# Moving the second layer's value and key products into the experts' blocks, and giving the experts' output two PSUM banks

## The chip, the cores and the metric

The kernel runs on one core of one Trainium2 chip. The metric is the device time of one execution in microseconds (us); lower is better.

## What is computed

The reference is a two-layer block with gates. x is (16, 128, 128): 16 tiles of 128 rows and 128 channels. ctx is (16, 77, 96). Everything is float32.

```python
x = x + tanh(g_xattn[0]) * attention0(layernorm(x), ctx)      # 16 heads of width 8, with biases and wo
x = x + tanh(g_ffn[0])   * experts(layernorm(x))              # 8 experts, 2 per row: silu(x w1a) * (x w1b), then w2
x = x + tanh(g_xattn[1]) * attention1(layernorm(x), ctx)      # keys and values: ctx @ Wkv.T, row mask
x = x + tanh(g_ffn[1])   * channel_mix(layernorm(x))          # mixes each row with the row before it
```

The routed layer sends each of the 2048 rows to its two best experts and adds both results, weighted by the softmax of the router's logits.

## The kernel before, in words

The five engines run from queues written out by hand; they meet at semaphores. The parts follow one another:

- **Setup.** ctx is transposed to `yT_sb`, and layer 0's keys and values are multiplied.
- **First attention** (`att0`): a pipeline over 16 tiles in slots t = 0 to 18. Beside it runs the routing: VectorE (DVE) picks the two experts of each row and works out its place in a table in DRAM, `expert_rows`, and GpSimd (POOL) scatters the normalised rows there, one indirect DMA for each tile and choice (L1077). The last 16 scatters are tiles 8 to 15, issued after the attention's last slot (`second_half`).
- **Last quarter of the routing** (`last_quarter`, L1187): in slot t = 18 TensorE (PE) turns the rest of the expert weights (L1536), multiplies the last logits and positions, and, between them, the "late products".
- **Late products** (`late_products`, L596): the second layer's values (n = 0 to 2, ten matmuls of 128 columns) and keys (n = 3 to 5, three matmuls of up to 462 columns), each group into one PSUM bank of `LATE_BANKS`. ScalarE (ACT) copies each group out (`late_copies`, L614), stores the values to DRAM (`store_second_values`, L628: two DMAs, 616 KB) and later loads them back in the layout of the attention with ten DMAs, 1.86 MB (`spread_second_values`, L634; the first of them waits for `v1_stored`). In the kernel before, n = 0 and 1 stand in slot t = 17, n = 2 to 5 in the last quarter, and the ten loads behind slots 4 to 13 of the experts.
- **Experts' blocks** (`experts`, L1491): 39 blocks of 128 rows, in slots s = -2 to 40. In slot s PE runs `inner(s)` (three matmuls, L1633 to L1635), `transpose_in(s+2)` (L1617), `outer(s-2)` (L1651) and `transpose_y(s-1)` (L1642). ACT runs `silu(s)`, `high(s+2)`, `gather(s-1)`. DVE runs `multiply(s)`, `low(s+2)`, `evict(s-2)`. SyncE (SP) loads block b+8 after it has stored block b; three output buffers `ob` (OBUF = 3) hold the stores, eight buffers `xblk` the loads. Blocks 0 to 8 hold only rows of tiles 0 to 7. Block 9 is the first that waits for the scatters of tiles 8 to 15 (`rows_scattered(sp, 1)`).
- The expert of a block is read from a packed word in SBUF (`value_load`, L1625), one word for eight blocks: before blocks 0, 8, 9, 17, 25 and 33, ahead of `inner`'s matmuls.
- `outer` writes one bank, `o_ps`; so `outer(b)` waits until `evict(b-1)` has read it (L1649).
- **Between blocks and second attention.** POOL, once blocks 0 to 22 are stored (`half_stored(pool, 0)`), gathers the rows back (L1740), two indirect DMAs for each tile. DVE adds them in `combine` in slots 29 to 40.
- **Second attention** (`att1`) and **channel mixing** end the kernel. In the second attention's first slots POOL also gathers tiles 8 to 15, the first of them once all 39 blocks are stored (`half_stored(pool, 1)`).

Of the kernel before, what the change touches and what calls it, by code (L numbers as in the profile page):

```python
# [14 lines left out]
P = 128  # L15
# [6 lines left out]
def flamingo_kernel(nc, x, ctx_768, mask_BxS_bk0, g_xattn, g_ffn, wq0, bq0, wk0, bk0, wv0, bv0, wo0, bo0,  # L22
# [18 lines left out]
    with ExitStack() as ctx:  # L41
# [937 lines left out]
        def routing():  # L979
# [127 lines left out]
            class Tensor:  # L1107
# [79 lines left out]
                def last_quarter(pe, turn):  # L1187
                    turn(pe, (4, 5))
                    pe.wait_ge(packed_ready, 1)
                    late_products(pe, 2)  # L1190
                    Tensor.positions(pe, QH)
                    Tensor.transpose_rows(pe, NQ - 1)
                    pe.wait_ge(late_read, 2)
                    turn(pe, (6, 7))
                    late_products(pe, 3)
                    Tensor.logits(pe, NQ - 1)
                    turn(pe, (8, 9))
                    late_products(pe, 4)
                    Tensor.positions(pe, NQ - 1)
                    turn(pe, (10, 11))  # L1200
                    late_products(pe, 5)

                def between(pe, s):
                    if s == -1:
                        Tensor.count(pe, 1)
                        pe.wait_ge(late_read, LATE)
                        keep_busy(pe, pbank(6), 2)
# [3 lines left out]
            class Vector:  # L1211
# [222 lines left out]
                def between(dve, s):  # L1434
# [4 lines left out]
                    if s == 5:  # L1439
                        Vector.words(dve, 1)  # L1440
# [33 lines left out]
            def words_ready(pe, h):  # L1474
                pe.wait_ge(packed_ready, h + 1)

            return dict(sync=sync, Pool=Pool, Tensor=Tensor, Vector=Vector, Scalar=Scalar,
                        table_rows_ready=table_rows_ready, rows_scattered=rows_scattered,
                        words_ready=words_ready)
# [11 lines left out]
        def experts(route):  # L1491
# [74 lines left out]
            o_ps = pbank(6)[:, 0:D]  # L1566
# [41 lines left out]
            def tensor(pe, between):  # L1608
# [10 lines left out]
                def inner(b):  # L1619
# [4 lines left out]
                    if j % PACK == 0:  # L1624
                        words[0] = pe.value_load(packed[0:1, h, j // PACK:j // PACK + 1],  # L1625
                                                 min_val=0, max_val=8 ** PACK - 1)
                    e = expert[b] = pe.snap((words[0] >> (3 * (j % PACK))) & (E - 1))
# [7 lines left out]
                    pe.matmul(h_ps(b), xbl[:, b % 2, :], wh, start=False, stop=True).then_inc(h_done, 1)  # L1635

# [8 lines left out]
                def outer(b):  # L1645
                    e = expert.pop(b)
                    pe.wait_ge(yT_ready, b + 1)
                    if b >= 1:
                        pe.wait_ge(o_ready, b)  # L1649
                    for i in range(2):  # L1650
                        mm = pe.matmul(o_ps, ybT[:, b % 2, P * i:P * i + P],  # L1651
# [5 lines left out]
                keep_busy(pe, pbank(7), 3)  # L1657
# [22 lines left out]
            def vector(dve, between):  # L1680
# [14 lines left out]
                def evict(b):  # L1695
# [3 lines left out]
                    dve.tensor_copy(ob[:, b % OBUF, :], o_ps).then_inc(o_ready, 1)  # L1699
# [13 lines left out]
            return dict(sync=sync, tensor=tensor, scalar=scalar, vector=vector, banks_read=banks_read,  # L1713
# [423 lines left out]
        with nc.Block() as block:  # L2137
# [19 lines left out]
            def _(pe):  # L2157
                def after0(pe, t):
# [5 lines left out]
                    if t == B + 1:  # L2164
                        late_products(pe, 0)
                    route["Tensor"].after_slot(pe, t)
                    if t == B + 1:
# [99 lines left out]
```

## Time and profile before

| | us |
|---|---|
| median of 3 runs (310.94 to 312.75) | 311.13 |
| profiled execution | 312.37 |
| its span, first to last instruction | 310.6 |

| engine | busy us | share of the span |
|---|---|---|
| PE | 275.1 | 89% |
| DVE | 230.5 | 74% |
| POOL | 189.1 | 61% |
| ACT | 155.0 | 50% |

The mean granted TensorE clock is 0.980 of full speed. The stages by the trace: the first attention ends near 117 us, the blocks run from 134 to 212 us, the second attention follows, and the channel mixing ends at 310.6 us. Times in rows count from the span's start. "PEld" is TensorE's weight load, "SPq", "ACTq" and "PEldq" are the queues that issue DMAs or registers' work, and "[x <-y]" behind a row is idle time of the engine before it and what ended it.

### The profile page before, as it was taken

The page shows a single profiled execution, that of the slowest core. Times are in us where ns is not written, and L with a number is a line of the kernel's source. Part 1 is how long each engine was busy: PE and PEld are TensorE (multiplying, and loading weights), DVE is VectorE, ACT ScalarE, POOL GpSimd, SP SyncE. Part 2 cuts the span into 40 slices and gives each one's busy share as a digit, 9 for nine tenths or more (in the row PEclk, how much of TensorE's full clock was granted, in tenths as well). Part 3 has the DMA queues.
Part 4 walks back from the last instruction along what each step waited for, and adds up shares of the span by engine and source line. Part 5 has one row for each costly group of instructions (what it writes and reads, how often), then busy time and mean ns, then how long its engine had stood idle before and what let it go on. Part 6 is the DMA issues. An engine that isn't in the chain of part 4 may idle for free.

```text
span 310.6 us, 8614 instructions
## 1 busy us (share of the span) xinstructions
PE 275.1 (89%) x2841; PEld 211.3 (68%) x2841; DVE 230.5 (74%) x734; ACT 155.0 (50%) x432; POOL 189.1 (61%) x341
## 2 busy tenths in 40 slices
PE   5796999999899989989299999997999997989993
PEld 4494667677677778757188777765666675667872
DVE  1744889988989989767145545777999998888984
ACT  3435445374465332665145555545557674576421
POOL 8466654745448775777101205777888889998511
PEclk9999999999999997999789999999999999999998
DMA  8990996000000010434545224431100010000012
GB/s 197 216 268 36 433 405 273 2 2 2 3 2 27 19 46 26 140 105 139 136 118 136 71 83 112 131 84 51 29 19 19 26 28 19 4 0 2 2 54 82
DMA packets 31188, 27.55 MB, mean 89 GB/s; under 512 B 4257, under 2 KB 29370, under 8 KB 30634
## 3 DMA queue, kind: packets, MB, share of 16 engines
q1 hardware_dynamic: 21874, 19.23, 19.5%
q0 software_dynamic: 2048, 4.20, 4.8%
q10 hardware_dynamic: 7224, 3.58, 4.7%
q8 instruction: 24, 0.39, 0.5%
q14 instruction: 18, 0.15, 0.2%
HBM read 11.82 MB, written 15.18 MB: 87 GB/s over the span
## 4 chain that ended last, share of the span: by engine, by line
PE 41%; POOL 23%; DVE 13%; issue 8%; ACT 3%; DMA 2%; ACTq 0%; DVEq 0%; POOLq 0%; SPq 0%
PE bank L364 6%; POOL expert_rows L1077 6%; PE scores_ps L1651 6%; PE scores_ps L380 5%; PE bank L340 4%; POOL back L1740 3%; PE bank L1633 3%; POOL kbd L235 3%; DVE mx L512 2%; PE bank L1635 2%; PE bank L1634 2%; POOL xs L309 2%; POOL tmp L303 2%; PE bank L1642 2%; POOL xrn L1909 2%
## 5 line engine op out<-in xcount | busy, mean ns | idle before, releaser
L455 ACT ACTIVATE pT<-bank 128x512 f32<-128x512 f32 (+1 forms) x96 | 47.1, 531 | 36.1 <-PE bank L340 36.1
L512 DVE TENSOR_REDUCE mx<-scores_ps 128x8 f32<-128x616 f32 x64 | 47.8, 787 | 7.0 <-PE scores_ps L380 7.0
L551 DVE TENSOR_TENSOR pr<-scores_ps,mx 128x512 f32<-128x512 f32 (+1 forms) x96 | 49.6, 572 | 0.6
L1740 POOL DMA_INDIRECT back<-expert_rows,row_of x32 | 31.4, 982 | 24.3 <-DMA expert_rows<-w_sb 15.7
L340 PE MATMUL bank<-ident,pr 128*128 128x128 f32 x320 | 45.7, 276 | 0.1
L340 PEld LDWEIGHTS bank<-ident,pr 128*128 128x128 f32 x320 | 36.1, 141 | 7.0 <-issue 6.7
L1077 POOL DMA_INDIRECT expert_rows<-xrn,row_of x32 | 31.5, 983 | 8.7 <-issue 8.4
L1685 DVE TENSOR_TENSOR w_sb<-w_sb,bank 128x256 f32<-128x256 f32 x39 | 16.3, 418 | 26.3 <-ACT w_sb L1664 26.2
L380 PE MATMUL scores_ps<-kbd,work 32*128 32x308 f32 x256 | 30.1, 469 | 4.2 <-DVE pr L551 3.5
L1651 PE MATMUL scores_ps<-w2T,w_sb 128*128 x156 | 26.8, 296 | 1.5 <-ACT w_sb L1676 1.1
L1651 PEld LDWEIGHTS scores_ps<-w2T,w_sb 128*128 128x128 f32 x156 | 21.3, 197 | 8.8 <-issue 7.1
L1664 ACT ACTIVATE w_sb<-bank 128x256 f32<-128x256 f32 x39 | 14.9, 383 | 18.2 <-PE bank L1635 18.2
L311 POOL TENSOR_TENSOR xs<-xs,tmp 128x128 f32<-128x128 f32 x16 | 7.3, 459 | 25.1 <-ACT tmp L476 22.3
L235 POOL TENSOR_TENSOR kbd<-kT,quad_mask 128x308 f32<-128x308 f32 x32 | 22.4, 702 | 0.0
L380 PEld LDWEIGHTS scores_ps<-kbd,work 32*128 32x128 f32 x256 | 13.0, 183 | 13.3 <-issue 10.9
L1676 ACT COPY w_sb<-bank 128x256 f32<-128x256 f32 x39 | 14.5, 373 | 15.0 <-PE bank L1642 14.9
L1633 PE MATMUL bank<-w1l,xbh 128*128 x39 | 19.3, 495 | 1.9 <-DVE xbl L1692 1.5
L364 PE MATMUL bank<-pT,ones_bd 128*32 128x128 f32 x384 | 19.8, 273 | 0.7 <-issue 0.7
L364 PE MATMUL bank<-pT,vbd 128*32 128x128 f32 x384 | 19.8, 277 | 0.0
L476 ACT COPY tmp<-bank 128x128 f32<-128x128 f32 (+1 forms) x32 | 10.5, 329 | 16.4 <-PE bank L390 13.8
L349 PE MATMUL bank<-pT,vbd 128*32 128x128 f32 x512 | 17.7, 276 | 0.0
L1692 DVE TENSOR_TENSOR xbl<-scores_ps,xbh 128x128 fp32r<-128x128 f32 x39 | 11.0, 283 | 7.7 <-ACT xbh L1670 7.7
(289 smaller groups left out, 654.8 us busy)
## 6 DMA issues: line engine op xcount, KB each, us to landing
expert_rows<-back SPq DMA_DIRECT2D x4, 2048.0 KB, 14.4
w_sb<-expert_rows SPq DMA_DIRECT2D x39, 64.0 KB, 1.8
expert_rows<-w_sb SPq DMA_DIRECT2D x39, 64.0 KB
w_sb<-in_L_ffn_w_dram SPq DMA_DIRECT2D x4, 512.0 KB, 5.9
xs<-in_x_dram ACTq DMA_DIRECT2D x4, 256.0 KB, 6.5
w_sb<-in_L_ffn_w_dram SPq DMA_DIRECT2D x4, 256.0 KB, 6.5
vc<-second_values ACTq DMA_DIRECT2D x2, 512.0 KB
vc<-second_values ACTq DMA_DIRECT2D x8, 104.0 KB
```

What stands on the lines that cost most here:

```text
L235: pool.tensor_tensor(kbd[:, u, :].rearrange("p (h k) -> p h k", h=HG), tile_kT[:, g, u, :].unsqueeze(1).to_broadcast([P, HG, S2]), quad_ma ...
L340: mm = pe.transpose(ps[:, P * i:P * i + P], pr[:, u, P * c:P * c + P], ident[:])
L349: mm = pe.matmul(os_ps[32 * j:32 * j + 32, P * a:P * a + P], left, pT[:, P * k:P * k + P], start=(n == REST and a == 0), stop=(n != REST), ...
L364: mm = pe.matmul(dst[32 * j:32 * j + 32, :], left, pT[:, P * k:P * k + P], start=first, stop=(n == ODD), skip_group_check=True)
L380: mm = pe.matmul(scores_ps[:, 512 * r:512 * r + HG * S2], qT[rows, u, :], kbd[rows, u, :], start=True, stop=True)
L455: act.activation(pT[:, lo:lo + P * len(chunks)], ps[:, 0:P * len(chunks)], ACT.Exp, scale=SCALE).then_inc(pT_ready, 1)
L512: dve.tensor_reduce(max_parts(v)[1 + half], sc[:, RG // 2 * half:RG // 2 * half + RG // 2], AX.X, ALU.max).then_inc(max_ready, 1)
L551: dve.tensor_tensor(part, ps, m.unsqueeze(3).to_broadcast(list(part.shape)), ALU.subtract).then_inc(shifted, 1)
L1077: pool.indirect_dma_start(xrow, bass.IndirectOffsetOnAxis(ap=row_of[:, b, k:k + 1], axis=0), xrn[:, b, :], None).then_inc(scattered[b // H ...
L1633: pe.matmul(h_ps(b), xbh[:, b % 2, :], wl, start=True, stop=False)
L1651: mm = pe.matmul(o_ps, ybT[:, b % 2, P * i:P * i + P], w2T[:, bass.ds(e, 1), i, :].rearrange("p a d -> p (a d)"), start=(i == 0), stop=(i ...
L1740: pool.indirect_dma_start(back[:, b, k, :], None, xrow, bass.IndirectOffsetOnAxis(ap=row_of[:, b, k:k + 1], axis=0)).then_inc(gathered[b % ...
```

## The change

- The six groups of late products leave slot t = 17 and the last quarter. They stand together behind slot s = 6 of the experts' blocks (`LATE_SLOT`), in banks 7 and 5 by turns. PE first waits until `evict(3)` and `low(7)` have read those banks; behind the six groups it waits until ACT has copied the last one.
- On ACT the six copies and the store of the values move behind slot 6; the ten loads back move from slots 4 to 13 to slots 7 to 16.
- Where products were in the last quarter, seven filling matmuls (`keep_busy`, three, two and two) are put.
- `o_ps` alternates between banks 6 and 7, so `outer(b)` waits for `evict(b-2)`. Since bank 7 also holds the counts and the packed words of the second table, `outer(1)` and `outer(3)` wait for their readers, and `words(1)` moves from slot 5 to slot 4 on DVE.
- The packed word of the next block is read (`fetch`) behind `inner`'s matmuls and no longer ahead of them.

```diff
-        LATE, LATE_VALUES = 6, 3
-        LATE_BANKS = (2, 3, 6, 6, 6, 6)
+        LATE, LATE_VALUES, LATE_SLOT = 6, 3, 6
+        LATE_BANKS = (7, 5, 7, 5, 7, 5)
         def late_products(pe, n):
-            if n < 2:
-                pe.wait_ge(att0["pT_ready"], 3 * B)
-            elif n > 2:
-                pe.wait_ge(late_read, n)
+            if n >= 2:
+                pe.wait_ge(late_read, n - 1)
...
                 def last_quarter(pe, turn):
                     turn(pe, (4, 5))
+                    Tensor.positions(pe, QH)
                     pe.wait_ge(packed_ready, 1)
-                    late_products(pe, 2)
-                    Tensor.positions(pe, QH)
+                    keep_busy(pe, pbank(6), 3)
                     Tensor.transpose_rows(pe, NQ - 1)
-                    pe.wait_ge(late_read, 2)
                     turn(pe, (6, 7))
-                    late_products(pe, 3)
                     Tensor.logits(pe, NQ - 1)
                     turn(pe, (8, 9))
-                    late_products(pe, 4)
+                    keep_busy(pe, pbank(6), 2)
                     Tensor.positions(pe, NQ - 1)
                     turn(pe, (10, 11))
-                    late_products(pe, 5)
+                    keep_busy(pe, pbank(6), 2)
...
-                    if s == 5:
+                    if s == 4:
                         Vector.words(dve, 1)
...
+            def counts_read(pe):
+                pe.wait_ge(table_step, 18)
...
-            o_ps = pbank(6)[:, 0:D]
+            def o_ps(b):
+                return pbank(6 + b % 2)[:, 0:D]
...
+                    if b + 1 < ALL:
+                        fetch(b + 1)
...
-                    if b >= 1:
-                        pe.wait_ge(o_ready, b)
+                    if b >= 2:
+                        pe.wait_ge(o_ready, b - 1)
+                    if b == 1:
+                        route["counts_read"](pe)
+                    if b == 3:
+                        route["words_ready"](pe, 1)
...
+                def between(s):
+                    if s == 4:
+                        pe.wait_ge(moe["o_ready"], 2)
+                    route["Tensor"].between(pe, s)
+                    if s == LATE_SLOT:
+                        pe.wait_ge(moe["o_ready"], LATE_SLOT - 2)
+                        pe.wait_ge(moe["x_low"], LATE_SLOT + 2)
+                        for n in range(LATE):
+                            late_products(pe, n)
+                        pe.wait_ge(late_read, LATE)
...
                 def between(s):
-                    if 4 <= s < 4 + V1_LOADS:
-                        spread_second_values(act, s - 4)
+                    if s == LATE_SLOT:
+                        for n in range(LATE):
+                            late_copies(act, n)
+                        store_second_values(act)
+                    if LATE_SLOT + 1 <= s < LATE_SLOT + 1 + V1_LOADS:
+                        spread_second_values(act, s - LATE_SLOT - 1)
```

## Rows read from the trace of the kernel before

**Rows 1.** The chain that ended last, 110 to 230 us: start us, us, what
```profile
122.18 1.09 POOL expert_rows L1077
...
146.32 5.73 DMA expert_rows<-xrn,row_of
152.22 1.80 DMA w_sb<-expert_rows
154.07 0.47 PE scores_ps L1617
```

**Rows 2.** The same chain, 205 to 311 us: its part on POOL, first and last
```profile
226.03 0.46 POOL vbd L258
...
284.40 0.47 POOL xs L309
```

**Rows 3.** DMA issues, 128:134 and then 147:148: x, KB, median us to landing
```profile
expert_rows<-xrn,row_of POOLq DMA_INDIRECT x6, 2.3
...
expert_rows<-xrn,row_of POOLq DMA_INDIRECT x1, 5.7
```

**Rows 4.** Timeline of ACT, 111 to 157 us: start us, us, engine, line
```profile
126.01 0.38 ACTq L630 DMA_DIRECT2D second_values<-v_sb  x1
...
133.54 0.43 ACT L626 COPY kT<-scores_ps 128x308 f32<-128x308 f32 x1
...
143.97 0.66 ACTq L640 DMA_DIRECT2D vc<-second_values  x1
```

**Rows 5.** DMA queues in 129:129.5: packets, MB, share of 16 engines
```profile
q10 hardware_dynamic: 156, 0.06, 57.5%
```

**Rows 6.** Windows: us, then PE, PEld, DVE, ACT, POOL busy us (x), PEclk, DMA share, GB/s
```profile
152.00:154.00 2.00, 0.00 (x0) 0.00 (x0) 0.00 (x0) 0.00 (x0) 0.00 (x0) 0.50 0.11 33
...
156.00:158.00 2.00, 2.00 (x8) 1.60 (x8) 0.70 (x4) 0.86 (x3) 0.00 (x0) 0.50 0.49 121
...
160.00:170.00 10.00, 10.00 (x63) 8.25 (x63) 5.30 (x21) 5.68 (x19) 0.07 (x1) 1.00 0.59 146
```

**Rows 7.** Timeline of PE, 111 to 137 us: a group of values, a group of keys
```profile
117.58 1.06 PE L606 MATMUL bank<-wv,yT_sb 96*128 96x128 f32 x8
...
127.37 0.94 PE L610 MATMUL scores_ps<-yT_sb,wk 96*128 96x462 f32 x2
```

**Rows 8.** Timeline of PE, 136 to 178 us: inner(7), turn of block 9, slot 10, inner(11)
```profile
147.13 0.48 PE L1633 MATMUL bank<-w1l,xbh 128*128 x1
...
154.07 0.47 PE L1617 MATMUL scores_ps<-ident,w_sb 128*128 128x128 f32 x1 [5.99 <-DMA w_sb<-expert_rows]
...
159.94 0.49 PE L1633 MATMUL bank<-w1l,xbh 128*128 x1
...
160.73 0.28 PE L1617 MATMUL scores_ps<-ident,w_sb 128*128 128x128 f32 x1
...
161.53 0.49 PE L1633 MATMUL bank<-w1l,xbh 128*128 x1
```

**Rows 9.** Waits, 171 to 199 us: engine, line, waited for, us, times, longest us
```profile
PEld scores_ps L1651 <- issue: 2.3, 8, 0.3
PEld bank L1633 <- issue: 1.7, 3, 0.6
```

**Rows 10.** Timeline of SP, 148 to 232 us: the stores of blocks 21 and 22
```profile
184.31 0.38 SPq L1594 DMA_DIRECT2D expert_rows<-w_sb  x1
...
185.90 0.38 SPq L1594 DMA_DIRECT2D expert_rows<-w_sb  x1
```

**Rows 11.** Timeline of POOL, 147 to 240 us
```profile
169.93 0.29 POOL L249 COPY vbd<-main_mask 128x128 f32<-128x128 f32 x1 [21.27 <-DMA vc<-second_values]
...
188.31 1.04 POOL L1740 DMA_INDIRECT back<-expert_rows,row_of  x1 [15.71 <-DMA expert_rows<-w_sb]
...
215.06 1.08 POOL L1740 DMA_INDIRECT back<-expert_rows,row_of  x1 [0.56 <-issue]
...
226.03 0.46 POOL L258 TENSOR_TENSOR vbd<-vc,main_mask 128x128 f32<-128x128 f32 x1 [0.63 <-PE bank L349]
```

More of the change, by code:

```diff
@@ L1205, in between @@
                         Tensor.count(pe, 1)
-                        pe.wait_ge(late_read, LATE)
                         keep_busy(pe, pbank(6), 2)
@@ L1617, in transpose_in, with fetch @@
                     pe.transpose(xT_ps(b), xblk[:, b % XBUF, :], ident[:]).then_inc(xT_done, 1)
-                def inner(b):
+                def fetch(b):
                     h = int(b >= FIRST)
@@ L1626, in inner @@
                                                  min_val=0, max_val=8 ** PACK - 1)
+                def inner(b):
+                    j = b - FIRST * int(b >= FIRST)
+                    if b == 0:
+                        fetch(0)
                     e = expert[b] = pe.snap((words[0] >> (3 * (j % PACK))) & (E - 1))
@@ L1656, in tensor @@
                 slots(((0, inner), (2, transpose_in), (-2, outer), (-1, transpose_y)), between)
-                keep_busy(pe, pbank(7), 3)
+                keep_busy(pe, pbank(1), 3)
             def scalar(act, between):
@@ L1698, in evict @@
                         dve.wait_ge(stored[b % OBUF], 16 * (b // OBUF))
-                    dve.tensor_copy(ob[:, b % OBUF, :], o_ps).then_inc(o_ready, 1)
+                    dve.tensor_copy(ob[:, b % OBUF, :], o_ps(b)).then_inc(o_ready, 1)
                 slots(((0, multiply), (2, low), (-2, evict)), between)
@@ L1711, in half_stored @@
                     pool.wait_ge(stored[k], 16 * len(range(k, ALL if h else HALF, OBUF)))
-            return dict(sync=sync, tensor=tensor, scalar=scalar, vector=vector, banks_read=banks_read,
+            return dict(sync=sync, tensor=tensor, scalar=scalar, vector=vector, banks_read=banks_read, o_ready=o_ready, x_low=x_low,
                         half_stored=half_stored, weights_begin=weights_begin, banks_free=banks_free,
@@ L2174, in _ @@
                                route["Tensor"].before_weigh)
-                moe["tensor"](pe, lambda s: route["Tensor"].between(pe, s))
+                def between(s):
[8 more added lines that the diff above has]
+                        pe.wait_ge(late_read, LATE)
+                moe["tensor"](pe, between)
                 att1["tensor"](pe, moe["banks_read"], at_once, at_once, mixing["Tensor"].after_slot,
@@ L2191, in after0 @@
                     if t == B + 2:
-                        for n in range(3):
-                            late_copies(act, n)
-                        store_second_values(act)
                         for n in range(3, LATE):
                             moe["weights_high"](act, (2 * n, 2 * n + 1))
-                            late_copies(act, n)
                     route["Scalar"].after_slot(act, t)
```

8 lines of the change are left out of this document (2 added, 6 removed).

## The prediction

> **What bounds the kernel now.** I read the engines' shares first (PE 89% busy) and then the chain that ended last, because a share says nothing about a single stage. From 122 to 146 us the chain is POOL alone: twenty scatters, 1.26 us apart, none waiting for data. The last is issued at 146.32 and takes 5.73 us to land; then block 9 is loaded in 1.80, and PE takes up its turn at 154.07 [rows 1]. PE has stood idle 5.99 us by then [rows 8]. So the late products in slot 17 and the last quarter cost nothing directly: PE is early there. The time to win lies in that hole and behind it.
>
> Two things make the hole dear. First, the landing: scatters between 128 and 134 us land in 2.3 us, the last one in 5.7 [rows 3]. What lies beside it is ACT's loads of the second values, the first issued at 143.97 [rows 4], two of 512 KB and then one of 104 KB before 148. Second, the clock: in the hole PE does nothing and the granted clock falls to 0.50 (1.2 GHz); PE still works at it between 156 and 158, and is back at 1.00 (2.4 GHz) from 160 [rows 6].
>
> Behind the hole PE sets the pace, one block each 1.59 us (159.94 to 161.53) [rows 8], and SP is nearly as slow: stores 21 and 22 stand 1.59 apart [rows 10], and this distance holds for many blocks. POOL starts its gathers at 188.31, when block 22 is stored, and the next one that has to wait is at 215.06, for all 39 blocks [rows 11]. From 226.03 to 284.40 the chain is POOL without a break [rows 2]. Hence the rule for this case: the end moves by as much as POOL's start at 188.31 moves, plus the little that POOL idles between 188 and 226, if PE gains at least as much.
>
> **Taken out in front.** Six groups leave PE before the blocks, and six copies leave ACT; the last copy, 0.43 us at 133.54 [rows 4], stands straight ahead of the table load that block 0 waits for. Seven filling matmuls take the place of four of the groups. I take 0.8 us earlier for block 0: 0.43 from the copy, the rest from shorter turns between PE, ACT and DVE. Bounds: 0 (the fillings eat it, or the clock stays low) and 1.3. The scatters gain nothing, since POOL is the bound there; their row numbers only come earlier.
>
> **Output in two banks.** Between 171 and 199 us `outer`'s weight load stands 8 times for 2.3 us in all [rows 9], in every second slot. ACT's `gather` ends 0.1 us or less ahead of DVE's `evict`, so a part of this wait stays. Per slot the gain lies between 0 and 2.3/17 = 0.14. In slots 0 to 6, where DVE also works out the second table, I take 0.7 in all (bounds 0 and 1.0). With 0.8 from above, inner(7) could start at 147.13 - 1.5 = 145.6 [rows 8].
>
> **The products behind slot 6.** A group of eight value matmuls takes 1.06 us and a full group of keys 0.94 [rows 7]. So 1.06 + 1.06 + 0.53 (half a group) + 0.94 + 0.94 + 0.63 (308 of 462 columns) = 5.16; ACT's last copy adds 0.43 [rows 4] and a semaphore 0.1. The drains of one group overlap the next and one wait for a bank comes in; I let these cancel. Sum 5.7 us, bounds 5.0 and 6.5. PE is free at 145.6 + 5.7 = 151.3, runs inner(7) in 0.8 (159.94 to 160.73 is the same piece) [rows 8], and can turn block 9 at 152.1.
>
> **Is block 9 there?** The ten loads of values now lie behind slots 7 to 16, so nothing large runs beside the last scatters. Landing between 2.3 and 5.7 us [rows 3]; I take 2.6, near the lower end, because that is what scatters without such company take. 146.32 + 2.6 = 148.9, then 0.2 and 1.8 for the load [rows 1]: 150.9. PE is later and sets the start: 154.07 - 152.1 = **2.0 us gained**.
>
> **The clock.** PE has work until 151.3 and goes straight on, so I expect 1.00 through slots 7 to 10. Before, from block 9's turn to inner(10) took 159.94 - 154.07 = 5.87 us [rows 8]. At full clock it is 0.8 and two slots of 1.59, 3.98. **Gain 1.9 us** (bounds 0, if the clock falls for another reason, and 2.2). The Trainium skill (TensorE: Matmul & The Clock Gate, section "HAM oscillation — how this bites in real kernels") prices a throttled stretch at its length times (1 - 1.2/2.4); for the 4.4 us or so that PE works at the lower clock this gives 2.2, an estimate, and the trace agrees within 0.3.
>
> **The new wait, on ACT.** The store of the values is issued as the last copy starts, at about 150.8. Before, it was issued at 126.01 and its last packets ran at 129.5 [rows 4, 5]: 3.5 us. So it lands at about 154.3. ACT meets the wait for it behind gather(6), at about 153.3, and then spends 0.66 on issuing the first load [rows 4]. Queued behind it is silu(8), wanted at 153.8; it starts at 155.0. high(10) stands behind silu(8), low(10) behind that on DVE, and PE's transpose_in(11) waits for it. **Loss 1.1 us** (bounds 0 and, were the store as slow as the last scatter, 3.3). The late second load issue (another 0.6) falls in ACT's idle time.
>
> So inner(10) starts at 152.1 + 3.98 + 1.1 = 157.2 and not at 159.94: **2.7 us**.
>
> **From slot 10 to store 22.** The word of blocks 17, 25 and 33 is now read behind matmuls; before, three such reads cost `inner`'s weight load 1.7 us in 28 [rows 9], only the one of slot 17 lying before store 22. PE gets below 1.59 a slot by this and by the two banks, but SP does not: from slot 10 on its 1.59 [rows 10] rules. I take 0.5 (bounds 0 and 1.2). POOL starts 3.2 us earlier. Between there and 226, POOL idles about 0.3 too long at 215.06 (0.56, its usual gap being 0.3) and 0.63 for PE at 226.03 [rows 11]. PE reaches that stage with more than POOL's gain: slots 23 to 38 still save two word reads (1.1) and some of the bank waits. So 0.9 more. **Total 3.2 + 0.9 = 4.1 us.**
>
> Hidden at no cost: POOL's wait for the spread values ended at 169.93 [rows 11]. Three slots later and 2.7 us earlier, it ends near 172, plus 2.5 us of copies, against gathers at 185. Cover 10 us. `pack` and `words(1)` stand in slot 4, ahead of block 9, in the hole; `fetch(9)` likewise.
>
> The profiled execution took 312.37 us, its span 310.6; the median is 311.13. 312.37 - 4.1 = 308.3 for a like execution, and 311.13 - 4.1 = **307.0** for the median.
>
> **Rivals.**
>
> 1. *No wait on ACT* (the store lands by 153.3): 1.1 more, 305.9. For it: the DMA engines have less beside the store than before. Against: 3.5 us is what the row shows. Chance 0.12.
> 2. *The scatters land no earlier* (5.7 us is their own, the last ones). Block 9 is turned at 154.07 as before; the clock's 1.9 stays, the wait on ACT is covered: 1.9 + 0.5 + 0.9 = 3.3, 307.8. Against it: 2.3 in [rows 3]. Chance 0.13.
> 3. *The products come late.* Nothing is won in front, so slot 7 starts 1.3 later: gain 2.8, 308.3. For it: PE has less work around 118 us and its clock may stay low for longer. Chance 0.12.
> 4. *The moved transfers hit the blocks* (slower). Stores and loads of blocks share the DMA engines with 616 KB and 1.86 MB in slots 7 to 17. If all land in 5.7 us [rows 3], the value store costs 2.2 more, and the three output buffers allow one block each (5.7 + 0.4)/3 = 2.03 us, 0.44 more than now, in ten slots: 4.4. 4.1 - 6.6 = -2.5, so 313.6. It decides from a landing of 4.4 us on (three slots of 1.59 less 0.4). Against it: the eight loads of 104 KB ran beside blocks before, and PE kept 1.59. The Trainium skill speaks for it (DMA: Bandwidth & Descriptors, "Queues, rings and completion order": each DMA engine takes turns between the queues that have work for it). Chance 0.08.
> 5. *The gain is lost on the way* by something not named, 1 to 3 us remaining: about 309. Chance 0.10.
>
> **How the numbers follow.** The forecast has 0.45, its own range 305.6 to 308.4. The range that should hold the time is 305.0 to 310.3: it leaves out rival 4 and the ends of 1 and 5. A measurement of this kernel can tell about 1% from no change, 3.1 us, so "faster" is below 308.0: 0.40 of the forecast, 0.12 of rival 1, 0.09 of rival 2, 0.05 of rival 3, together 0.66. Slower is rival 4, 0.08. The rest, 0.26, is within 1%.
>
> **What would show it.** Late products near 145.6 to 151; the last scatter's landing below 3 us; block 9's turn near 152, without a long idle time before it; PEclk 1.00 in 150 to 160; silu(8) behind a wait of about 1 us on ACT; SP at 1.59 a block; POOL's first gather near 185; POOL unbroken from there to 281. The forecast is wrong if block 9's turn still ends a DMA wait, if ACT stands for more than 2 us in slot 7, or if POOL waits for DVE or PE between 190 and 226.

## The result, and the profile after

| | before | after |
|---|---|---|
| median, us | 311.75 (310.94 to 312.75) | 317.69 (314.19 to 318.25) |
| ratio, 95% interval | | 1.017 [1.010, 1.024] |
| profiled execution, us | 312.37 | 314.19 |
| its span, us | 310.6 | 312.5 |

The change makes the kernel 1.7% slower; the forecast was 307.0, 1.3% faster than the 311.13 of the three runs known then (a fourth is counted in here). The profiled execution is the quickest of its four. A second set of runs of the same kernel (label after_again, below) has a profile of 317.2 us, near the median; both are shown where they differ. Since spans start a little differently, I count here from the first scatter of tiles 8 to 15 (122.18 before, 122.03 after, 121.53 in after_again) where it matters.

PE, kernel after: start us, us, line, [idle time before <- what ended it]. L604 are the values, L608 the keys, L1637 `inner`, L1616 `transpose_in`.

```profile
136.55 0.49 PE L1637 MATMUL bank<-w1l,xbh 128*128 x1 [0.48 <-DVE xbl L1702]
...
146.83 2.44 PE L604 MATMUL scores_ps<-wv,yT_sb 96*128 96x128 f32 x20
149.45 2.46 PE L608 MATMUL scores_ps<-yT_sb,wk 96*128 96x462 f32 x6 [0.19 <-ACT v_sb L620]
152.70 0.49 PE L1637 MATMUL bank<-w1l,xbh 128*128 x1 [0.79 <-ACT kT L624]
...
154.07 0.30 PE L1616 MATMUL scores_ps<-ident,w_sb 128*128 128x128 f32 x1 [0.41 <-issue]
...
159.65 0.49 PE L1637 MATMUL bank<-w1l,xbh 128*128 x1
...
166.22 0.33 PE L1616 MATMUL scores_ps<-ident,w_sb 128*128 128x128 f32 x1 [2.60 <-DMA w_sb<-expert_rows]
```

The products fill the hole as meant: the 5.99 us of idle time ahead of block 9 [rows 8] are gone, and the last scatter lands in 2.2 us where it took 5.7 [rows 3]. But block 9 is turned at 154.07, as before: PE begins the products at 146.83 and not at 145.6, and from their end to the turn it needs 1.37 us and not 0.8. And a new hole stands at 163.6 to 166.2, ahead of block 14. What fills it is a load of one block. The chain of waits there:

```profile
157.17 0.39 ACT w_sb L1674
158.44 0.36 SPq L1593
159.56 6.61 DMA w_sb<-expert_rows
166.54 0.58 PE scores_ps L1661 x4
```

Before, such a load took 1.80 us [rows 1]. DMA issues of the kernel after in 160:162: the queues' packets, MB and share of 16 engines, then issues with KB each and median us to landing (q10 is ACT's queue, q1 is SP's):

```profile
q10 hardware_dynamic: 698, 0.36, 84.2%
q1 hardware_dynamic: 205, 0.09, 31.0%
...
vc<-second_values ACTq DMA_DIRECT2D x2, 104.0 KB
expert_rows<-w_sb SPq DMA_DIRECT2D x2, 64.0 KB
w_sb<-expert_rows SPq DMA_DIRECT2D x1, 64.0 KB, 6.2
```

Windows of the kernel after (columns as in [rows 6]: PEclk, DMA share and GB/s stand last):

```profile
152.00:154.00 2.00, 0.96 (x3) 0.48 (x3) 0.00 (x0) 0.67 (x2) 1.36 (x2) 1.00 0.78 223
154.00:156.00 2.00, 1.93 (x8) 1.83 (x9) 1.21 (x5) 0.46 (x3) 0.00 (x0) 0.60 0.71 190
156.00:158.00 2.00, 2.00 (x9) 1.62 (x8) 0.70 (x4) 0.81 (x3) 0.00 (x0) 0.54 0.32 82
158.00:160.00 2.00, 2.00 (x15) 1.67 (x14) 0.95 (x6) 1.10 (x4) 0.00 (x0) 1.00 1.01 232
160.00:162.00 2.00, 2.00 (x14) 1.68 (x13) 1.10 (x5) 1.09 (x4) 0.00 (x0) 1.00 1.19 231
...
164.00:166.00 2.00, 0.00 (x0) 0.00 (x0) 0.42 (x1) 0.04 (x1) 0.00 (x0) 1.00 1.05 175
```

The reader should see two things. The DMA engines are full from 158 to 166, and up to 164 most of it is ACT's bulk loads (81 to 88% for ACT's queue, 12 to 38% for SP's). And the clock drops to half in 154:158, behind a stretch of 2 us (152:154) in which PE was busy for 0.96; in after_again it was busy for 1.21 there, and the clock stays at 1.00.

ACT and POOL of the kernel after, for [rows 4] and [rows 11]:

```profile
151.96 0.38 ACTq L628 DMA_DIRECT2D second_values<-v_sb  x1
...
155.96 0.66 ACTq L638 DMA_DIRECT2D vc<-second_values  x1
157.17 0.38 ACT L1674 ACTIVATE w_sb<-bank 128x256 f32<-128x256 f32 x1 [0.91 <-PE bank L1639]
```

```profile
177.09 0.29 POOL L249 COPY vbd<-main_mask 128x128 f32<-128x128 f32 x1 [23.22 <-DMA vc<-second_values]
...
191.07 1.04 POOL L1750 DMA_INDIRECT back<-expert_rows,row_of  x1 [11.30 <-DMA expert_rows<-w_sb]
```

POOL's first gather is 2.8 us later than before (188.31), and 5.6 us later in after_again (193.90); the span minus the start of this gather is 121.4 and 121.6, before 122.3. So the loss arises ahead of the gather. Against before, counted from the scatter, after_again has lost 1.7 us at block 0, 1.5 at block 9's turn, nothing (-0.1) at inner(10), and 6.2 at the gather: the clock held behind block 9 gives the start's loss back, and then 6.4 us go between slot 10 and block 22's store.

### The profile page after: what moved, and what is told of

Same layout as the page of the kernel before. It is cut to its first block, busy times and chain, and to the rows that moved or that the text cites. A ratio compares the mean times of both kernels' runs of the same rounds, so it can differ in the third digit from the quotient of the medians.

```text
span 312.5 us, 8644 instructions
## 1 busy us (share of the span) xinstructions
PE 278.4 (89%) x2855; PEld 214.3 (69%) x2855; DVE 231.1 (74%) x734; ACT 155.9 (50%) x432; POOL 189.4 (61%) x341
## 4 chain that ended last, share of the span: by engine, by line
PE 46%; DVE 19%; POOL 9%; issue 6%; ACT 5%; DMA 4%; SPq 2%; ACTq 0%; DVEq 0%; POOLq 0%
PE bank L364 6%; PE scores_ps L380 6%; PE scores_ps L1661 5%; DVE pr L551 4%; PE bank L340 4%; DMA w_sb<-expert_rows 4%; DVE mx L512 3%; PE bank L1637 3%; PE bank L1639 2%; PE bank L1638 2%; PE bank L1648 2%; POOL xrn L1919 2%; ACT pT L455 2%; PE bank L416 2%; PE bank L334 2%
## 5 line engine op out<-in xcount | busy, mean ns | idle before, releaser
L1661 PE MATMUL scores_ps<-w2T,w_sb 128*128 x156 | 25.7, 289 | 1.1 <-ACT w_sb L1686 1.1
L1637 PE MATMUL bank<-w1l,xbh 128*128 x39 | 19.3, 494 | 1.4 <-ACT kT L624 0.8
L1639 PE MATMUL bank<-w1h,xbl 128*128 x39 | 15.7, 401 | 0.0
```

Source lines behind the costliest of these rows:

```text
L1637: pe.matmul(h_ps(b), xbh[:, b % 2, :], wl, start=True, stop=False)
L1661: mm = pe.matmul(o_ps(b), ybT[:, b % 2, P * i:P * i + P], w2T[:, bass.ds(e, 1), i, :].rearrange("p a d -> p (a d)"), start=(i == 0), stop= ...
```

## The experiments

The theories at first: **A**, the ten bulk loads, moved behind slot 6, fill the DMA engines just as the blocks' own loads come; **B**, the new order around slot 6, the banks and the word read cost the time; **C**, the last scatters land late of themselves. Later ones stand where they arose. Ratios are to the kernel before, run beside it; its medians in the four sets were 312.09, 311.66, 312.19 and 312.92 us.

### One part at a time

**few_loads**: the kernel after, with nearly no bulk in the loads. It leaves out the second layer's values of tiles 2 to 15.

```diff
-                act.dma_start(vc[KM * r:KM * r + KM, :, 0, 1, :], rows[0:KM]).then_inc(v1_spread, 16)
+                act.dma_start(vc[KM * r:KM * r + KM, 0:2, 0, 1, :], rows[0:KM, 0:2]).then_inc(v1_spread, 16)
```
(and so the small ones; `vc` is cleared elsewhere)

> The changed kernel, but its ten loads of the second layer's values bring only tiles 0 and 1 of 16 (0.23 MB and not 1.86 MB), so the second attention of tiles 2 to 15 works on zeros; POOL clears their place while it waits. Everything else stays. Theory A (the moved loads fill the DMA engines just when the blocks' own loads come, in the profile after 158 to 167 us, where one block's load took 6.61 us to land): no block load above 3 us before slot 16, the PE idle time of 2.6 us at 166 us gone, block 9 still turned at about 154; time 3 to 7 us below the changed kernel, so 308 to 314. Theory B (the loss comes from the order of PE and ACT around slot 6 and not from the DMA engines): within 1 us of the changed kernel, about 317.

Measured 310.93 us, ratio 0.998 [0.994, 1.001]: by the ratios 1.9% or some 6 us under the kernel after. DMA issues of few_loads in 160:162:

```profile
q1 hardware_dynamic: 308, 0.14, 24.3%
q10 hardware_dynamic: 73, 0.03, 5.5%
...
w_sb<-expert_rows SPq DMA_DIRECT2D x2, 64.0 KB, 1.9
```

The same load lands in 1.9 us, the new hole is gone, the clock stays at 1.00 from 148 on. Theory A holds. But with the collision away entirely the change is only even with before, so the forecast's 4 us of gain are missing for some other reason.

**products_only**: the kernel after with one output bank and the word read ahead of `inner`, as before (and a wait for the second table's words ahead of the products, since they share bank 7).

```diff
-            def o_ps(b):
-                return pbank(6 + b % 2)[:, 0:D]
+            o_ps = pbank(6)[:, 0:D]
...
-                    if b >= 2:
-                        pe.wait_ge(o_ready, b - 1)
+                    if b >= 1:
+                        pe.wait_ge(o_ready, b)
```

> The products, copies, store and loads moved as in the changed kernel, but the output in one bank and the word of the experts read ahead of the matmuls, as before. Theory A (the moved transfers are the loss, the two other edits are a small gain that SP hides): as slow as the changed kernel or up to 2 us slower, 316 to 320, with a block load above 5 us between 156 and 168 us. Theory B (two banks and the early read of the word change the pace so that SP falls behind, the loss is theirs): near the kernel before, 311 to 313.

315.55 us, 1.012 [1.006, 1.018], a little below the range expected. Most of the loss is there without banks and fetch.

**banks_fetch**: the kernel before with only the two banks and the early word read (the inverse of the diff above, on the kernel before).

> The kernel before with only the two output banks and the early read of the word; products, store and loads stay where they were. Theory A: 0 to 2 us faster than before, 309.5 to 311.5: PE's slots get shorter than 1.59 us, SP's 1.59 holds them up, and the gain up to the store of block 22 is about 0.5 us; block 9 still turned at 154. Theory B: slower than before by over 2 us, 313 or more, with waits for block loads behind slot 25.

311.07 us, 0.996 [0.992, 1.000]. Theory B falls: these edits do no harm to the kernel before and give it perhaps 0.4%. In the changed kernel they show no gain, since products_only, without them, stands at 1.012 and the kernel after at 1.017 and 1.018.

**early_loads**: the kernel before with only the bulk loads moved, forward.

```diff
-                    if 4 <= s < 4 + V1_LOADS:
-                        spread_second_values(act, s - 4)
+                    if -2 <= s < -2 + V1_LOADS:
+                        spread_second_values(act, s + 2)
```

> The kernel before with nothing changed but the place of the ten loads of the second values: behind slots -2 to 7 of the experts and not 4 to 13. Theory A (what these loads meet in the DMA engines decides): the last scatter lands in under 3.5 us and not 5.73, block 9 is turned 2 to 3 us earlier, near 151.3, and the time falls by 2 to 4 us, to 307 to 309.5. Theory C (the late landing is the scatters' own, not the loads'): landing stays above 5 us, time within 0.7 us of before.

310.39 us, 0.994 [0.990, 0.997]. PE, early_loads:

```profile
149.14 0.49 PE L1633 MATMUL bank<-w1l,xbh 128*128 x1
...
152.10 0.33 PE L1617 MATMUL scores_ps<-ident,w_sb 128*128 128x128 f32 x1 [2.01 <-DMA w_sb<-expert_rows]
```

Both time and turn gain less than theory A expected. The idle time ahead of block 9, 5.99 us before [rows 8], is 2.01 us here, but that is not 4 us won: counted from the first scatter, block 9 is turned 1.8 us earlier, and inner(7), at 149.14, starts 2.2 us later, because the loads now stand beside those of the first blocks (one of these takes 7.17 us). Here block 9's load is issued at 149.36, directly behind a store, and waits for no scatter. What the loads had done to the hole shows better in paced_loads_alone (below), where they come after the scatters and inner(7) stands where it did: the last scatter lands in 2.23 us, and PE waits 2.41 us for block 9. PE of paced_loads_alone:

```profile
148.97 0.33 PE L1619 MATMUL scores_ps<-ident,w_sb 128*128 128x128 f32 x1 [2.41 <-DMA w_sb<-expert_rows]
```

So some 3.5 of the 6 us of the hole had been made by the bulk loads beside the scatters, and theory C falls.

### Where else the forecast gain went

**after_again**: the kernel after once more.

> The changed kernel once more, beside the runs that follow. Every theory: the ratio of the first measurement, 1.017, so about 317.5 us; the profile again has DMA engines full in 158:166 and block loads that land in 4.7 to 6.6 us. A landing under 3.5 us there with the same time would speak against the moved bulk loads as the cause.

317.35 us, 1.018 [1.014, 1.021]. PE, after_again, with two windows of it:

```profile
137.29 0.49 PE L1637 MATMUL bank<-w1l,xbh 128*128 x1 [0.51 <-DVE xbl L1702]
...
154.90 0.30 PE L1616 MATMUL scores_ps<-ident,w_sb 128*128 128x128 f32 x1 [0.42 <-issue]
...
167.16 0.47 PE L1616 MATMUL scores_ps<-ident,w_sb 128*128 128x128 f32 x1 [3.70 <-DMA w_sb<-expert_rows]
```

```profile
160.00:162.00 2.00, 2.00 (x14) 1.49 (x13) 0.82 (x3) 1.29 (x5) 0.00 (x0) 1.00 1.24 227
...
166.00:168.00 2.00, 0.84 (x4) 0.83 (x5) 0.04 (x1) 0.27 (x1) 0.00 (x0) 0.79 0.85 147
```

The stall at block 14 recurs with 3.70 us, and the clock falls behind it, so the slots that should catch up run slower too. The chain that ended last shows how it comes about, from the store of the values through ACT to SP's load:

```profile
153.20 3.33 DMA second_values<-v_sb
...
156.55 0.66 ACTq L638
...
157.31 0.40 ACT w_sb L1674
...
159.70 7.41 DMA w_sb<-expert_rows
```

**paced**: the kernel after, the same bytes in smaller pieces over more slots.

```diff
+        V1_PARTS = 2 * (P // KM)
+        V1_LOADS = V1_PARTS + P // KR
...
+            if n < V1_PARTS:
+                r, g = n // 2, slice(B // 2 * (n % 2), B // 2 * (n % 2) + B // 2)
+                act.dma_start(vc[KM * r:KM * r + KM, g, 0, 1, :], rows[0:KM, g]).then_inc(v1_spread, 16)
...
+                    first = LATE_SLOT + 1
+                    if first <= s < first + 2 * V1_PARTS:
+                        if (s - first) % 2 == 0:
+                            spread_second_values(act, (s - first) // 2)
+                    elif first + 2 * V1_PARTS <= s < first + V1_PARTS + V1_LOADS:
+                        spread_second_values(act, s - first - V1_PARTS)
```

> The changed kernel with the same bytes spread over more slots: the two big loads of the second layer's values (the first two of ten) are cut in halves by tiles, one half in every second slot from slot 7, then the eight small ones in slots 15 to 22. Theory A (the bulk loads, issued back to back, fill the DMA engines just when the blocks' own loads come): block loads in 158:166 land in under 3.5 us, most of the 6.8 us that few_loads gained comes back, 311 to 313 us, and Pool's wait for these loads, now until about 186, stays just ahead of the gathers. Rival A2 (the bytes cost what they cost wherever they lie behind slot 6): 315 us or more, with landings of 3 to 4 us spread over 25 us.

312.68 us, 1.001 [0.998, 1.004]: 4.7 us under after_again, which ran beside it. Windows of paced:

```profile
160.00:162.00 2.00, 2.00 (x15) 1.68 (x14) 0.89 (x4) 1.09 (x4) 0.00 (x0) 1.00 0.44 106
```

The bytes themselves are not the cost, their density is. The last load ends POOL's wait only at 185.24, but its copies are done by 187.92, and the first gather follows block 22's store by 2.42 us, as before (2.41, [rows 10, 11]). So the late loads still held nothing up, with 1.5 us to spare. SP and POOL of paced:

```profile
187.03 0.38 SPq L1595 DMA_DIRECT2D expert_rows<-w_sb  x1
...
189.45 1.04 POOL L1752 DMA_INDIRECT back<-expert_rows,row_of  x1 [1.52 <-issue]
```

**banks_fetch_early**: banks_fetch and early_loads together.

> The kernel before, with the two output banks and the early word read, and with the bulk loads ten slots of two earlier (slots -2 to 7): both single edits together, the products left where they were. If their gains add (0.9959 and 0.9938): 0.990, about 309.0 us. Rival (both take from the same stretch, TensorE's own pace of 1.5 to 1.6 us a block behind slot 8): 0.994, 310.3 us. TensorE's wait for block 9's load is 2 us in both.

309.41 us, 0.994 [0.990, 0.997]: the rival's ratio, so the two gains hardly add. The profile has what the early loads cost: PE waits 2.51 us for a block's load at 142.4.

**keys_late**: as banks_fetch_early, and the keys alone go to slot 6, with one filling in the place of each of the three groups.

```diff
-                    late_products(pe, 4)
+                    keep_busy(pe, pbank(6), 1)
...
+                    if s == 6:
+                        pe.wait_ge(moe["o_ready"], 4)
+                        pe.wait_ge(moe["x_low"], 8)
+                        for n in range(LATE_VALUES, LATE):
+                            late_products(pe, n)
+                        pe.wait_ge(late_read, LATE)
```

> As banks_fetch_early, but the three products of the keys (2.5 us of TensorE, with their copies) are moved from the last quarter to slot 6, where TensorE waits 2 us for block 9; no bulk transfer moves with them, since values, store and loads stay. Theory E (the idea of the change is sound, only its transfers spoil it): the first block begins 0.5 to 1.5 us earlier and the wait for block 9 is filled, 1 us or more under banks_fetch_early. Theory F (the stretch ahead of the blocks is not TensorE's to shorten, other engines pace it, and the wait is too short by now): the first block begins within 0.3 us of where it did, the products and their last copy end 1 us or so behind block 9's landing, and the time is 0 to 1.5 us above banks_fetch_early.

310.02 us, 0.993 [0.989, 0.996]: no gain over banks_fetch_early. Block 0 does not start earlier: it stands 13.57 us behind the first scatter, 12.42 in banks_fetch_early. What differs is the clock, 0.58 and 0.57 in 120:124 here and 1.00 there. That led to theory G.

### The clock in the last quarter

Windows of the kernel before, and then of the kernel after:

```profile
118.00:120.00 2.00, 1.25 (x12) 1.06 (x10) 1.90 (x8) 0.42 (x1) 0.00 (x0) 1.00 0.06 16
120.00:122.00 2.00, 2.00 (x14) 1.94 (x15) 1.87 (x20) 0.00 (x0) 1.27 (x2) 0.69 0.00 0
122.00:124.00 2.00, 2.00 (x11) 2.00 (x11) 1.56 (x8) 0.58 (x1) 1.51 (x2) 0.50 0.10 33
124.00:126.00 2.00, 1.65 (x15) 1.54 (x14) 0.87 (x4) 1.87 (x5) 1.49 (x2) 0.96 0.11 33
```

```profile
118.00:120.00 2.00, 0.77 (x7) 0.78 (x7) 1.89 (x6) 0.23 (x1) 0.00 (x0) 1.00 0.02 4
120.00:122.00 2.00, 2.00 (x13) 1.85 (x12) 1.87 (x20) 0.51 (x1) 1.27 (x2) 0.57 0.00 0
122.00:124.00 2.00, 2.00 (x11) 1.87 (x10) 1.90 (x7) 0.66 (x2) 1.67 (x2) 0.50 0.10 33
124.00:126.00 2.00, 2.00 (x7) 1.80 (x8) 1.05 (x5) 0.00 (x0) 1.39 (x3) 0.50 0.11 33
```

Without the first two products PE is busy 0.77 us of 118:120 and not 1.25; it stays at 0.50 (1.2 GHz) until 127, in after_again until almost 130. There the three fillings run:

```profile
124.28 2.66 PE L123 MATMUL scores_ps<-kT,ident 128*128 128x231 f32 x6
```

Put in to hold the clock, they come when it has fallen and cost 2.66 us, straight ahead of the transposes that the last logits wait for.

**paced_filled**: as paced, fillings moved to where the first products had stood; the three, two and two in the last quarter become one each.

```diff
                     if t == B + 1:
                         moe["turn_weights"](pe, (2, 3))
+                        pe.wait_ge(att0["pT_ready"], 3 * B)
+                        keep_busy(pe, pbank(2), 2)
                     route["Tensor"].after_slot(pe, t)
+                    if t == B + 1:
+                        keep_busy(pe, pbank(2), 2)
...
-                    keep_busy(pe, pbank(6), 3)
+                    keep_busy(pe, pbank(6), 1)
```

> As paced, and TensorE's fillings in the last quarter lie elsewhere: four fillings stand where the first two products stood in the kernel before (behind the third and fourth transposed weights, just ahead of and behind the logits), and one each is left at the three places that had 3, 2 and 2. Theory G (with the products gone from there TensorE idles 1.7 us at 117.6:119.2, its granted clock falls to 0.50 until 127 or 129, and every step of the last quarter is twice as long, so the blocks begin late): the clock stays at 1.00 or falls shorter, the first block starts 12.4 to 13.5 us behind the second half's first scatter (14.5 to 15.8 in the changed kernel, 12.4 with the products in front and the clock up), and 1 to 2 us come off, about 311 us. Rival G2 (ScalarE's and VectorE's casts of the weights pace the quarter): start and time as in paced.

309.21 us, 0.993 [0.990, 0.996], against 1.001 for paced. PE and windows of paced_filled:

```profile
132.48 0.49 PE L1639 MATMUL bank<-w1l,xbh 128*128 x1 [0.49 <-DVE xbl L1704]
```

```profile
120.00:122.00 2.00, 2.00 (x20) 1.88 (x18) 1.93 (x12) 1.07 (x2) 1.53 (x2) 1.00 0.00 0
122.00:124.00 2.00, 1.72 (x14) 1.39 (x14) 1.84 (x7) 0.08 (x1) 1.66 (x2) 1.00 0.21 66
```

The clock is 1.00 throughout, and block 0 starts 11.84 us behind the first scatter (120.64). It is 14.52 in the kernel after, 15.76 in after_again and 14.03 before; in early_loads, with the products in front and the clock at 1.00, it is 12.43. So taking the products away is worth 0.6 us in front, and the fallen clock costs 1.6 us before. After, it costs 2.7 to 3.9, together with the fillings: the edit also takes four of the seven out of the last quarter, and no run parts the two. Nor is block 0's start steady in one arrangement: with the whole products in front it lies between 12.42 and 15.42 (banks_fetch), with all six gone and the change's fillings between 14.52 and 16.07. Over all profiles of this study the clock fell in 120:124 in all six with the products gone and the fillings as the change has them, in six of the eight with the products in front, and in none of the four with fillings where PE had idled. Theory G holds for the clock; how much of the time is the clock's and how much the fillings' own stays open.

**after_filled**: the kernel after with these fillings and nothing else, to split the loss.

> The changed kernel with its transfers as they are; only the fillings moved as in paced_filled (2 and 2 around the logits, 1, 1, 1 behind). If the two causes add: paced_filled against paced was 1.1% (0.9931 / 1.0009... 0.992), so 1.017 x 0.992 = 1.009, about 315 us, with the clock at 1.00 in 120:130, the first block 12 us behind the first scatter of the second half, and block loads of 5 to 6.6 us still there. Rival (the transfers then only collide earlier and eat the gain): 317.5 us.

314.69 us, 1.007 [1.003, 1.010], against 1.018 without: the place of the fillings, and with it the clock in the last quarter, was 1.1% of the loss. (The 1.1% that this expectation takes for paced_filled against paced is 0.8% by its own division.) Block 0 stands at 11.85, and the loads collide as before (DMA share 1.22 in 158:160). Paced's share is 1.7% (1.018 to 1.001). Together that is more than the whole loss of 1.8%.

### The place of the products

**products_front_paced**: both banks and the early word read, products in their old place, and the loads late and thin.

```diff
-                    if -2 <= s < -2 + V1_LOADS:
-                        spread_second_values(act, s + 2)
+                    if 8 <= s < 8 + V1_LOADS:
+                        spread_second_values(act, (0, 4, 1, 5, 2, 6, 3, 7, 8, 9, 10, 11)[s - 8])
```
(against banks_fetch_early; halves as in paced)

> The products, copies and store in their old place, both banks and the early word read, and the bulk loads late and paced (two big ones in halves, alternating with the small ones, one a slot in slots 8 to 19). Against paced it differs by the place of the products. Theory H (at slot 6 the products end behind block 9's landing and so cost more there than they free in front): 2 to 3 us under paced, about 309.5, TensorE's wait for block 9 is 1 to 2 us, no wait over 1 us for blocks 2 to 4. Rival (the place is worth the predicted 2 to 3 us the other way once the transfers are tamed): 1 us or more above paced.

307.81 us, 0.988 [0.984, 0.991], faster than both kernels of the case. Against paced it differs by the schedule of the loads too, so the worth of the place is read from between_same_loads below. PE waits 3.05 us for block 9, more than expected, 1.28 for a later one, and for none of blocks 2 to 4. POOL of products_front_paced:

```profile
176.14 0.29 POOL L249 COPY vbd<-main_mask 128x128 f32<-128x128 f32 x1 [27.46 <-DMA vc<-second_values]
...
184.87 1.04 POOL L1757 DMA_INDIRECT back<-expert_rows,row_of  x1 [6.07 <-DMA expert_rows<-w_sb]
```

The first gather at 184.87 is the 185 that the forecast wanted from moving the products.

**small_between** and **small_front** cut each product to one tile, at slot 6 (on few_loads) and in front (on banks_fetch_early):

```diff
-                for c in range(4 * n, min(4 * n + 4, V1_FULL + 1)):
+                for c in range(4 * n, 4 * n + 1):
...
-                mm = pe.matmul(ps[:, 0:len(group) * S2], wk01[:, 1, :], yT[:, group[0]:group[-1] + 1, :],
+                mm = pe.matmul(ps[:, 0:S2], wk01[:, 1, :], yT[:, group[0]:group[0] + 1, :],
```

> As few_loads (products at slot 6, spread loads cut to tiles 0 and 1), but each of the six products computes one tile alone: 3 of 10 value products, 3 one-tile key products; their copies are whole. It leaves the rest of the second layer's keys and values out. Theory H (the products' own length sets block 9's turn, 153.2 where its load could have allowed 150): products and copies take about 3.5 us, the turn comes 1.5 to 2.5 us earlier, 308.5 to 309.5 us. Rival (something behind slot 8 paces anyway, and the turn does not matter): 310.9, as few_loads.

309.42 us, 0.991 [0.988, 0.995], with few_loads at 0.998 [0.994, 1.001]. Shorter products at slot 6 seem to gain, some 0.6% or 2 us, though the two intervals just touch. Products and copies take 3.91 us there, 2 us less than in the kernel after. Block 0 stood 16.07 us behind the scatter and the clock fell again in 154:158, so the profile hides a part of the gain. The products' own length probably counts at slot 6.

> As banks_fetch_early (products ahead of the blocks), with the six products cut in the same way, in their old place. It prices what they cost there. If TensorE paces the last quarter, the first block starts 1.5 to 2 us earlier (10.5 us behind the second half's first scatter) and 1 us or more comes off 309.4. If the casts of the weights pace it, or if the shorter products let the clock fall (theory G), the start is the same or later, and the time is 309.4 or more: then nothing was to be had in front by moving them.

309.09 us, 0.992 [0.989, 0.995], against 0.994 for the whole products. In front, leaving out seven of the ten value products and most of the keys gives nothing that can be measured; block 0 starts later (16.69 us), the clock being 0.50 from 122 to 142. Whether they cost something there while the clock holds, this run doesn't show.

**between_same_loads**: as paced_filled, with the load schedule of products_front_paced.

> As paced_filled (products at slot 6, fillings moved), with the load schedule of products_front_paced (slots 8 to 19, big halves and small ones in turn). Its ratio against products_front_paced (0.9876) gives the worth of the place alone. Theory H (at slot 6 the products cost 1 to 2 us more than in front, as their 5.9 us end behind block 9's landing): 0.991 to 0.994, 309.5 us. Rival (with the clock held, the place is worth the forecast gain): 0.983 or less, 307 us.

310.18 us, 0.989 [0.983, 0.995]. **front_filled**: as products_front_paced, one filling ahead of the first product and one behind it.

```diff
+                        pe.wait_ge(att0["pT_ready"], 3 * B)
+                        keep_busy(pe, pbank(2), 1)
                         late_products(pe, 0)
+                        keep_busy(pe, pbank(3), 1)
```

> As products_front_paced, with one filling ahead of the first product and one behind it, where TensorE idles 0.7 and 0.8 us before its clock falls to 0.50 in 120:124. If the clock is what that costs: 1.00 in 118:126 and up to 1.6 us earlier blocks (12.4 us behind the first scatter in place of 14.0), 306.5 to 307.5 us. If fills here only lengthen the chain: 307.8 or more.

307.84 us, 0.983 [0.979, 0.988]. These two ran side by side and differ, but for the fillings' exact places, by the place of the products. The intervals overlap, so I take from it only that slot 6 is no better than the front. Their profiles agree: POOL's first gather stands 63.8 us behind the first scatter with the products at slot 6, 63.2 with them in front. The fillings in front did raise the clock to 1.00 in 120:124 and bring block 0 to 12.42, as the first branch said, but not the time below products_front_paced's. PE then waits 4.87 us for block 9 in place of 3.05, and there the clock falls; a window of front_filled:

```profile
150.00:152.00 2.00, 0.95 (x4) 0.94 (x5) 0.14 (x1) 0.27 (x1) 0.00 (x0) 0.50 0.22 66
```

**paced_loads_alone**: the kernel before with the load schedule of products_front_paced and nothing else.

> The kernel before with only the bulk loads' schedule of products_front_paced; one output bank and the late word read stay. If contention is all that products_front_paced gained by: 0.988 to 0.990. If banks and fetch give their 0.4% (banks_fetch, 0.9959) on top: 0.992.

308.97 us, 0.989 [0.983, 0.994]. The schedule of the bulk loads, without any other edit, gives about 1.1%; the fastest kernels of this study have 1.2% and 1.7%, with intervals that overlap this one.

## Why the prediction was wrong

What held, by its own steps:

- *The products take 5.7.* 146.83 to 152.70 is 5.87.
- *Slots 0 to 6 gain 0.7.* From inner(0) to where inner(7) could start it is 10.28 us, and 10.92 before [rows 8]: 0.64.
- *The last scatter lands in 2.6.* 2.2.
- *The end moves by as much as POOL's start, plus 0.9.* From the first gather to the end of the span it is 121.0 to 121.9 us in the fourteen kernels with two banks, and 122.3 to 122.5 in the four with one, whatever went on ahead of it. The two groups are 1.0 us apart in their middles, the forecast's 0.9.
- *SP's 1.59.* It still rules: in the kernel after, stores follow each other by 1.58 to 1.59 us between 180 and 188, though PE does a slot in 1.51 where it may (168.67 to 170.18). This fits the little that two banks and the early word gave (banks_fetch, 0.4%).

What failed:

1. **"Behind the hole PE sets the pace", and the cost of the moved transfers.** The sum had nothing for them; their price stood in rival 4. The sign was right there, the place wrong: it worked the cost out through stores and output buffers. DVE waits for a store once in 148:172, for 0.3 us; in after_again once for 2.46, but it is free again at 165.42, while PE waits for its load until 167.16. So what bound was the load. SP issues block 14's load at about 159.6, and PE wants it at 163.6: 4 us of cover, where the forecast knew only that a load takes 1.80. At 6.61 us (7.41 in after_again) the rest is idle time, 2.60 here and 3.70 there, and in after_again the clock falls on top. Thinning the loads gave 4.7 us back, taking most of them away some 6. "The eight loads of 104 KB ran beside blocks before" was no evidence: before, the two big loads ran in the hole, with no block's load that PE was short of.
2. **"I take 0.8 us earlier for block 0."** It came 0.5 us later, in after_again 1.7. The bound "0 (the fillings eat it, or the clock stays low)" took a lower clock for a lost gain; it is a loss, since each step of the last quarter then takes up to twice as long. Rival 3 had this mechanism and gave it 1.3 us; with the fillings' own time it is 1.1% by after_filled, about 3.4 us. The Trainium skill (TensorE: Matmul & The Clock Gate, "HAM oscillation — how this bites in real kernels") would price the 7 us at 0.50 (120 to 127) at 3.5, an estimate; block 0's start shows 2.7 for it and the ratio 3.4, both with the moved fillings in them. The rest of the way to block 9's turn went wrong in the same direction: 154.07 is 2.0 us behind the 152.1 of the sum. The products start 1.2 us late and take 0.2 more. Then 0.6 goes behind inner(7), where the moved word read now stands ahead of block 9's turn (0.41 us of "issue"); the sum had priced that piece at 0.8, and it takes 1.37. In products_only, with the word read ahead of `inner`, it is 0.79.
3. **"PE has work until 151.3 and goes straight on, so I expect 1.00 through slots 7 to 10."** One profile has 0.60 and 0.54 in 154:158, the other 1.00. Where it held, block 9's turn to inner(10) took 4.26 us (forecast 3.98, and 5.1 with the wait on ACT of the next point); where not, 5.58, near the 5.87 of before. The gain of 1.9 exists and can't be counted on.
4. **The 1.1 us wait on ACT** was right in kind and too large. In the first profile it does not show: the clock is low, the load behind `gather(6)` is issued at 155.96, and silu(8) waits for PE. In after_again it is on the chain that ended last: the store lands in 3.33 us (forecast 3.5), ACT issues the load at 156.55, and silu(8) starts at 157.31, some 0.5 us behind the end of inner(8). In after_filled, with the store at 3.64 us, it is 0.9. Block 14's load is issued at the end of the same chain, so this delay stands ahead of the stall at block 14.
5. **The hole was not there to be filled.** The forecast read 5.99 us of idle time as room, and put the products into it. More than half of it was the loads' doing: paced_loads_alone takes 3.6 us off it with no product moved. What is left, 2.4 us there and up to 4.9 in front_filled, is shorter than the 5.87 of products and copies.

So the bulk transfers were the main lever, and the place of the fillings the second. The diff moved these transfers from beside the scatters to beside the blocks' loads.

## What to carry to other kernels

When a step moves, price its transfers against what they will stand beside: find, for each latency-bound transfer there, how long it may take before an engine stands (here 4 us), and spread bulk copies so that it stays below. Ask what made a hole before filling it; here the same transfers did, and moving those alone was the better change. Work that is moved away leaves idle time behind, and the clock may fall there: when it goes, put fillings where it stood, not behind the point at which the clock has already dropped.

## What was not expected of the hardware

- A 64 KB load from SP's queue took 6.2 to 7.4 us beside 104 KB loads of ACT's queue already issued, with ACT's queue at 73 to 105% of 16 engines; it took 1.9 us with the same loads cut to 13 KB.
- Within one kernel, the clock behind the products fell in one profile (0.60 and 0.54 in 154:158) and held in the other (1.00). In small_front it stayed at 0.50 from 122 to 142 while PE's rows show it busy in nearly all of that time, and the kernel was not measurably slower for it. That POOL's scatters, and then the landing of the last, set that stretch would explain it.
